# A gated layer and soft mixture of experts on 8 cores: x loaded first, an f32 attention product summed in one bank, and norms of mu from squares over a second copy of mu

**Trace summary.** The page is one execution under the profiler, slowest core; times in us unless marked ns, Lnnn a source line. Parts: engine busy times, 40 slices in busy tenths (PEclk is TensorE's granted clock), DMA queues, the critical chain, the costliest instruction groups (busy, mean ns, idle before and its releaser), DMA issues.

```text
span 215.9 us, 2675 instructions; the slowest of 8 cores (211.6 to 215.9 us)
## 1 busy us (share of the span) xinstructions
PE 173.7 (80%) x857; PEld 141.4 (65%) x857; DVE 150.7 (70%) x290; ACT 101.5 (47%) x218; POOL 115.6 (54%) x122
## 2 busy tenths in 40 slices
PE   0010663689798997999979999799999899999993
PEld 0000441466686885788868887688888688879782
DVE  2388999999998677344997976764618756669522
ACT  2059469039143624126737767132594323855320
POOL 1049797279765957101946687703289223333770
PEclk9999996599999998899997999999999999999998
DMA  6889800000002000082051005511010211110312
GB/s 159 237 288 370 296 11 2 0 0 0 3 2 85 12 0 9 0 296 93 0 190 58 0 0 137 215 39 49 2 52 0 97 49 52 50 49 3 94 52 97
DMA packets 6237, 16.98 MB, mean 79 GB/s; under 512 B 1088, under 2 KB 1088, under 8 KB 5200
## 3 DMA queue, kind: packets, MB, share of 16 engines
q1 hardware_dynamic: 6224, 16.81, 24.0%
HBM read 16.29 MB, written 0.52 MB: 78 GB/s over the span
## 4 chain that ended last, share of the span: by engine, by line
PE 45%; DVE 25%; ACT 13%; issue 8%; DMA 4%; POOL 3%; SPq 1%; ACTq 0%; DVEq 0%; POOLq 0%
PE bank_logits L1027 16%; PE bank_acc L1027 12%; DVE wT_lo L765 4%; DMA x_own<-x 4%; DVE wts_lo L302 3%; PE bank_turn L1027 3%; PE bank_slots L1147 2%; ACT rows L516 2%; ACT mu_squares L572 2%; PE bank_turn L1132 2%; PE bank_acc L1089 2%; ACT wts_hi L559 2%; DVE wts_hi L840 2%; PE bank_z L1027 2%; DVE rows L823 2%
## 5 line engine op out<-in xcount | busy, mean ns | idle before, releaser
L430 POOL TENSOR_SCALAR w_hi<-w_raw 128x512 fp32r<-128x512 f32 x16 | 10.7, 668 | 36.4 <-PE bank_acc L1027 36.3
L1027 PE MATMUL bank_logits<-uT_hi,wts_hi 128*128 128x512 f32 x56 | 23.2, 414 | 2.8 <-DVE wts_lo L302 2.8
L1027 PE MATMUL bank_logits<-uT_hi,wts_lo 128*128 128x512 f32 x56 | 22.7, 405 | 0.0
L1027 PE MATMUL bank_logits<-uT_lo,wts_hi 128*128 128x512 f32 x56 | 22.5, 401 | 0.0
L432 POOL TENSOR_TENSOR w_lo<-w_raw,w_hi 128x512 fp32r<-128x512 f32 x16 | 21.1, 1320 | 1.3
L416 POOL TENSOR_TENSOR mu_squares<-mu_squares 128x1024 f32<-128x1024 f32 x4 | 9.6, 2404 | 21.5 <-ACT mu_squares L572 21.5
L296 POOL TENSOR_TENSOR wts_lo<-wts_raw,wts_hi 128x512 fp32r<-128x512 f32 x15 | 20.2, 1360 | 1.1 <-ACT wts_hi L559 1.1
L602 ACT ACTIVATE e_hi<-bank_turn 128x512 fp32r<-128x512 f32 x16 | 9.5, 591 | 22.8 <-PE bank_turn L1132 22.8
L1089 PE MATMUL bank_acc<-wT_hi 128*128 128x512 f32 x28 | 10.2, 528 | 10.8 <-ACT wT_hi L532 10.8
L559 ACT ACTIVATE wts_hi<-wts_raw 128x512 fp32r<-128x512 f32 x32 | 18.3, 619 | 0.0
L789 DVE TENSOR_TENSOR l_scaled<-bank_logits,inv_bc 128x512 f32<-128x512 f32 x14 | 9.6, 687 | 11.3 <-PE bank_logits L1027 11.3
(11 more groups left out here) (193 smaller groups left out, 532.8 us busy)
## 6 DMA issues: line engine op xcount, KB each, us to landing
wts_raw<-w SPq DMA_DIRECT2D x4, 1024.0 KB, 11.2
wts_raw<-mu SPq DMA_DIRECT2D x4, 1024.0 KB, 8.4
w_raw<-w SPq DMA_DIRECT2D x16, 256.0 KB, 2.6
rows<-ctx_w SPq DMA_DIRECT2D x4, 256.0 KB, 4.0
b_bc<-b SPq DMA_DIRECT2D x4, 256.0 KB, 11.8
x_own<-x SPq DMA_DIRECT2D x2, 256.0 KB, 7.4
x_rest<-x SPq DMA_DIRECT2D x2, 256.0 KB, 7.1
out<-x_own SPq DMA_DIRECT2D x2, 256.0 KB, 2.1
```

What stands on the lines that cost most here:

```text
L430: nc.gpsimd.tensor_scalar(w2_hi[:, e % W2_SLOTS, :], w2_raw[:, e % 2, :], 1.0, 1.0, ALU.mult, ALU.mult).then_inc(w2_hi_done, 1)
L1027: ins = nc.tensor.matmul(dst, a, c, start=start and n == 0, stop=stop and n == len(passes) - 1, skip_group_check=not check)
```

**Timings so far.**

- median of 3 runs: 216.99 us
- the profiled execution's own time: 217.73 us
- its span, slowest core (core 4): 215.9 us
- TensorE busy / VectorE busy: 173.7 us (80%) / 150.7 us (70%)
- ScalarE busy / GpSimd busy: 101.5 us (47%) / 115.6 us (54%)
- VectorE busy in 20 to 30, 30 to 40, 40 to 50, 50 to 60 us: 9.77, 9.93, 9.19, 9.76 us
- TensorE busy in the same stretches: 6.07, 2.93, 8.82, 8.91 us
- granted TensorE clock in the same stretches, share of full: 1.00, 0.69, 0.80, 1.00

**Task.**

```
xq = quant_dequant_act_1x128(layernorm(x))         # fp8 e4m3 rounding, one scale per token and 128 channels
wq = quant_dequant_weight_128x128(ctx)             # one scale per 128x128 block
x  = x + tanh(g_xattn) * einsum(xq, wq)
v  = layernorm(x); x_ln = layernorm(v) * gamma + beta
logits   = (x_ln / |x_ln| * scale) . (mu / |mu|)   # |mu| over D, for each expert and slot
dispatch = softmax over tokens; combine = softmax over all 16*128 slots
h   = gelu(dispatch' . x_ln . W1 + b1)
out = x + tanh(g_ffn) * combine . (h . W2 + b2)
```

**Modification.** The loads are reordered (x's first tile ahead of ctx, ctx in two loads, x and ctx laid out by partition on the host, gamma and beta as one vector, the three scalars as one). The rounded x is scaled back before the product, and ctx is no longer split, so the product of a tile is four f32 matmuls into one bank and has one `gate`. Adding and taking the magic number of all eight tiles is VectorE's. The statistics of x are all taken by VectorE's batch-norm instructions. A second copy of mu, laid out with slots on the partitions, is loaded for every group (1 MB each), squared in place on ScalarE with an accumulated sum, and clamped on GpSimd. The orders of all engines' programs are changed to match.

```diff
-            for t in range(NT):
-                sp.dma_start(rows[:, t, :], ctx_w[t * P:(t + 1) * P, :]).then_inc(ctx_in[t], 16)
-            sp.dma_start(x_tile(0), x[0:P, :]).then_inc(x_in[0], 16)
+            sp.dma_start(x_tile(0), x[:, 0:D]).then_inc(x_in[0], 16)
+            for i in range(2):
+                pair = slice(i * KD // 2, (i + 1) * KD // 2)
+                sp.dma_start(w_rows[:, pair, :], ctx_w[:, pair, :]).then_inc(ctx_in[i], 16)
...
+            def load_mu_rows(g):
+                if g >= 1:
+                    sp.wait_ge(mu_sq_done, g * G)
+                sp.dma_start(mu_row[:, :, :], mu_rows[g]).then_inc(mu_row_in, 16)
...
-            def product(t, k):
...
-                nc.tensor.matmul(dst, xT[:, t % 2, k, :], wT_hi[:, k, :], start=True, stop=False)
-                nc.tensor.matmul(dst, xT[:, t % 2, k, :], wT_lo[:, k, :], start=False, stop=True).then_inc(prod_done, 1)
+            def product(t, ks=tuple(range(KD))):
...
+                for k in ks:
+                    if t == 0:
+                        pe.wait_ge(w_hat_done, k + 1)
+                    ins = nc.tensor.matmul(PRODUCT_BANKS[t % 2][:, :], xT[:, t % 2, k, :], row(k), start=k == 0, stop=k == KD - 1)
...
-                nc.vector.scalar_tensor_tensor(x_tile(t), PRODUCT_BANKS[n % len(PRODUCT_BANKS)][:, :], attn_scale[:, t, k:k + 1], x_tile(t),
-                                               ALU.mult, ALU.add).then_inc(x1_done, 1)
+                nc.vector.scalar_tensor_tensor(x_tile(t), PRODUCT_BANKS[t % 2][:, :], tgx[:, :], x_tile(t), ALU.mult, ALU.add).then_inc(x1_done, 1)
...
-            def low_weights(k):
-                dve.wait_ge(wT_hi_done, k + 1)
-                for nb in range(D // P):
-                    cols = slice(nb * P, (nb + 1) * P)
-                    ins = nc.vector.scalar_tensor_tensor(wT_lo[:, k, cols], row(k)[:, cols], dequant[:, k, nb:nb + 1],
-                                                         wT_hi[:, k, cols].bitcast(F32), ALU.mult, ALU.subtract)
-                ins.then_inc(wT_lo_done, 1)
...
+            def round_rows(n):
+                make_magic(n)
+                add_magic(n)
+                take_magic(n)
...
-                nc.scalar.activation(mu_squares[:, cols], wts_raw[:, place, cols], ACT.Square).then_inc(mu_sq_done, 1)
+                nc.scalar.activation(mu_row[:, j, :], mu_row[:, j, :], ACT.Square, accum_out=mu_sumsq[:, e:e + 1]).then_inc(mu_sq_done, 1)
...
-            def sum_squares(g):
-                pool.wait_ge(mu_sq_done, (g + 1) * KD)
-                sq = mu_squares
-                link.then(nc.gpsimd.tensor_tensor(sq[:, 0:2 * W], sq[:, 0:2 * W], sq[:, 2 * W:4 * W], ALU.add))
-                nc.gpsimd.tensor_tensor(sq[:, 0:W], sq[:, 0:W], sq[:, W:2 * W], ALU.add).then_inc(mu_sum_done, 1)
...
             def warm_up(products):
 
 
-                pe.wait_ge(wT_hi_done, KD // 2)
                 for n in range(products):
-                    nc.tensor.matmul(bank["acc0"][:, :], wT_hi[:, 0, 0:P], wT_hi[:, 0, :], start=True, stop=True)
+                    nc.tensor.matmul(bank["acc0"][:, 0:P], ones[:, :], ident[:, :], start=True, stop=True)
...
             low_w1(pool, nc.gpsimd, 1, 1)
+            root(1, 1, var_done, rstd_done)
             low_w1(pool, nc.gpsimd, 1, 2)
+            low_w1(pool, nc.gpsimd, 1, 3)
+            low_w1(pool, nc.gpsimd, 2, 0)
             low_w1(pool, nc.gpsimd, 2, 1)
+            low_w1(pool, nc.gpsimd, 2, 2)
             low_w1(pool, nc.gpsimd, 2, 3)
```

More of the change, by code:

```diff
@@ L38, with flamingo_half @@
 LOGIT_ROOM = 60.0
[L41 to L43 removed]
+def flamingo_half(nc, x, ctx_w, knobs, gains, mu, mu_rows, w1, b1, w2, b2, out):
+    E, H, D = w2.shape
+    N = x.shape[1] // D * P
     KD, NT, NG = D // P, N // P, E // G
@@ L109, in flamingo_half @@
         x_own = sb("x_own", [P, OT, D])
+        x_rows = sb("x_rows", [P, NT, D])
+        gains_bc = sb("gains_bc", [P, 2, D])
         b1_bc = sb("b1_bc", [P, 2, W])
@@ L116, in sb1 @@
                 return first.enter_context(nc.sbuf_tensor(name, shape, dt))
-            wT_hi, wT_lo = sb1("wT_hi", [P, KD, N], F32R), sb1("wT_lo", [P, KD, N], F32R)
-            xT = sb1("xT", [P, 2, KD, P], F32R)
+            w_rows = sb1("w_rows", [P, KD, N])
+            xT = sb1("xT", [P, 2, KD, P])
+            magic = sb1("magic", [P, 2, D])
             x_rest = sb1("x_rest", [P, NT - OT, D])
-            magic = sb1("magic", [P, NT, D])
-            rows = sb1("rows", [P, NT + 1, D])
-            gam, bet = sb1("gam", [P, D]), sb1("bet", [P, D])
         e_hi, e_lo = sb("e_hi", [P, 2, NT, S], F32R), sb("e_lo", [P, 2, NT, S], F32R)
@@ L140, in row @@
         def row(n):
-            return rows[:, n if n <= NT else n - NT - 1, :]
+            return w_rows[:, n, :] if n < NT else x_rows[:, n - NT, :]
         def by_block(ap):
@@ L158, in flamingo_half @@
         consts_in, gains_in, b2_in = sem("consts_in"), sem("gains_in"), sem("b2_in")
-        ctx_in = [sem(f"ctx_in{t}") for t in range(NT)]
-        x_in = [sem(f"x_in{t}") for t in range(NT)]
+        ctx_in = [sem(f"ctx_in{i}") for i in range(2)]
+        x_in = [sem(f"x_in{t}") for t in range(NT - 1)]
         w1_in = [sem(f"w1_in{g}") for g in range(NG)]
         mu_in = [sem(f"mu_in{g}") for g in range(NG)]
+        mu_row_in = sem("mu_row_in")
         b1_in = [sem(f"b1_in{i}") for i in range(2)]
@@ L165, in flamingo_half @@
         out_written = [sem(f"out_written{t}") for t in range(OT)]
-        wT_hi_done, wT_lo_done = sem("wT_hi_done"), sem("wT_lo_done")
+        w_hat_done, x_hat_done = sem("w_hat_done"), [sem(f"x_hat_done{t}") for t in range(NT)]
         consts_done, tanh_done, shift_done = sem("consts_done"), sem("tanh_done"), sem("shift_done")
@@ L274, in scale_rows, with scale_back @@
             scaled_blocks(eng, n, quant).then_inc(q_scaled[n], 1)
[L276 to L291, removed]
+        def scale_back(engine, eng, t):
+            engine.wait_ge(q_rounded[NT + t], 1)
+            scaled_blocks(eng, NT + t, dequant).then_inc(x_hat_done[t], 1)
         def low_w1(engine, eng, g, k):
@@ L353, in _ @@
             load_mu(0)
+            load_mu_rows(0)
             load_b1(0)
             load_b1(1)
-            for n in range(NT, 2 * NT):
-                sp.wait_ge(q_rounded[n], 1)
             load_w2(0)
             load_w2(1)
-            sp.wait_ge(turned, len(TURNS))
-            sp.wait_ge(squares_done, NT)
             sp.dma_start(b2_raw[:, :], b2).then_inc(b2_in, 16)
@@ L368, in _ @@
             load_mu(2)
+            load_mu_rows(2)
             load_w2(2)
@@ L392, in root @@
                 nc.gpsimd.tensor_tensor(rstd[:, which, t:t + 1], stat[:, which, t, 7:8], mhalf[:, 0:1], ALU.pow).then_inc(done, 1)
[L394 to L404, removed]
             def inverse_length(t):
@@ L455, in _ @@
-            add_magic(pool, nc.gpsimd, 5)
-            x_mean(3)
-            low_w1(pool, nc.gpsimd, 1, 0)
[L458 to L462, removed]
+            root(0, 1, x_var_done, x_rstd_done)
+            low_w1(pool, nc.gpsimd, 0, 0)
+            low_w1(pool, nc.gpsimd, 0, 1)
+            root(1, 0, var_done, rstd_done)
@@ L523, in keep, with weights_back, tokens_back @@
                 if what == "x" and t >= 2:
-                    act.wait_ge(prod_done, (t - 1) * KD)
+                    act.wait_ge(prod_done, t - 1)
                 nc.scalar.activation(hi, src, ACT.Copy).then_inc(turn_hi_done, 1)
-            def keep_weights(k):
+            def weights_back(k):
                 act.wait_ge(q_rounded[k], 1)
                 for nb in range(D // P):
-                    cols = slice(nb * P, (nb + 1) * P)
-                    ins = nc.scalar.activation(wT_hi[:, k, cols], row(k)[:, cols], ACT.Copy, scale=dequant[:, k, nb:nb + 1])
-                ins.then_inc(wT_hi_done, 1)
+                    a = row(k)[:, nb * P:(nb + 1) * P]
+                    ins = nc.scalar.activation(a, a, ACT.Copy, scale=dequant[:, k, nb:nb + 1])
+                ins.then_inc(w_hat_done, 1)
+            def tokens_back(t):
+                act.wait_ge(q_rounded[NT + t], 1)
+                for kb in range(KD):
+                    a = row(NT + t)[:, kb * P:(kb + 1) * P]
+                    ins = nc.scalar.activation(a, a, ACT.Copy, scale=dequant[:, NT + t, kb:kb + 1])
+                ins.then_inc(x_hat_done[t], 1)
             def tanh_gains():
-                act.wait_ge(consts_in, 16 * 3)
-                nc.scalar.activation(tgx[:, :], gx[:, :], ACT.Tanh).then_inc(tanh_done, 1)
-                nc.scalar.activation(tgf[:, :], gf[:, :], ACT.Tanh).then_inc(tanh_done, 1)
+                act.wait_ge(consts_in, 16)
+                nc.scalar.activation(tgx[:, :], gx, ACT.Tanh).then_inc(tanh_done, 1)
+                nc.scalar.activation(tgf[:, :], gf, ACT.Tanh).then_inc(tanh_done, 1)
             def keep_lengths():
@@ L628, in _ @@
-            keep_weights(1)
+            weights_back(0)
+            weights_back(1)
```

(181 more changed lines are left out.)

254 lines of the change are left out of this document (68 added, 186 removed).

**Outcome.** The edit cost 9.7% of the run time.

The changed kernel is slower: 1.097 times the time before, 95% interval 1.091 to 1.104. It took 237.73 to 238.05 us, 238 in what follows, against 216.75 us (median of four) before. Two of its four timed runs (244.72 and 246.04 us), in which some cores ran at a clock of 0.84 where the others had 0.93, are left out of the comparison. The profiled execution took 237.73 us, with a span of 235.9 us on its slowest core, core 7.

The account below looks back on a forecast made before the run. VectorE was taken to bound the kernel up to about 45 us, then TensorE, through the loop too. A loop 5 to 6 us earlier plus 1 to 2 us from mu's norms made 7 us: 210 us, range 204 to 216.5 us.

Parts of the forecast that it names:

- with small gaps: From the first project at 49.74 us to the twelfth's end at 95.3 us, TensorE bounds the kernel, nearly without waiting.
- The first project 10 us earlier: Front of the kernel: the first project comes near 40 us, 10 us earlier, through less VectorE work and x's earlier arrival.
- VectorE 7 us lighter in the front: Nearly all ahead of the first project: ctx's split and twelve gates go, magic steps and statistics come, 7 us less.
- GpSimd paces the low parts of W1, the third group ready near 49 us, 2 us of waits: Twelve low parts take 16.5 us, so the second and third project wait, taking back about 2 us of the ten.
- f32 products at 0.9 us, 3.5 us in all: On TensorE, 0.9 us for 0.46 per product; the eight of the last two tiles add 3.5 us.
- The sum: Loop 5 to 6 us earlier, allowing for closed gaps and waits, plus 1 to 2 us from mu's norms: 7 us.
- The wait for the lengths stays: The matmul pair at 84.35 us still waits, as GpSimd reaches the lengths behind two low parts of mu.
- 1 to 2 us from mu's norms: In the loop the norms' matmuls and sums go, ScalarE still spends 2.1 us of squares per group; 1 to 2 us gained.
- The named way to the other side: Half clock at the f32 products and added engine delays put the first project at 48 us: 220 us; no separate chance.

Follow-up runs that it names:

- the fuller reordering: Changed kernel with only the front's orders mended more widely on VectorE, ScalarE and GpSimd for x's third and fourth tiles and W1's third group: 228.35 us, 1.050.

**Why the prediction was wrong.**

Forecast were 210 us and a gain; measured were 238 us and a loss of 21 us.

**The main cause.** The changed programs put work on x's last two tiles behind evictions of projects (the reading of a project's result out of its bank) that it does not need, and the high parts of W1's third group behind the scaling of the third of these tiles, so TensorE, VectorE and ScalarE wait for each other in turn. TensorE's waits between its first and twelfth project rose from 3.4 to 22.0 us, and two projects behind such gaps ran at a granted clock of 0.50 and took 4.5 us more. With nothing changed but the place of the fourth tile's steps the kernel took 226.3 us instead of 238; with the high parts of W1's third group moved as well, 224.8 us. So 13 of the 21 us came back with every operation kept (as ratios to the kernel before, from 1.097 to 1.033). The remaining 8 us are read from the trace of that last kernel and were not removed by any run: its stretch of projects is 61.0 us long against 45.4 us before. Waits make up 13.1 us of it against 3.4 us, the third project still took 5.3 us at a clock of 0.50 instead of 2.7, and the longer product accounts for 3.2 us. Of these 15.6 us, 9 are offset by an earlier first project (44.6 us) and a shorter loop (116.9 us). With the product made short in that order the kernel took 221.6 us, 3.2 us less.

**The step that failed.** The prediction took over from the trace before that TensorE bounds the kernel from the first project on, "with small gaps", and added durations of work. For waits behind the first project it allowed 2 us, for GpSimd, and none for x's tiles. Small gaps were right before because the order kept every tile's rounding ahead of its need: the third tile was rounded at 48.5 us, ahead of the first project, and the fourth one's steps ran between gates while TensorE had projects to do. The diff rewrites exactly these orders, and the prediction did not follow x's third and fourth tiles through them. In the new program of VectorE the fourth tile's statistics (`x_stats(3)`) stand behind the low part of the second turned tile. That waits for ScalarE's high part of it, which stands behind the third project's eviction (`split_y(0, 2)`), and so for the third project; TensorE too turns that tile only then. VectorE stood idle for 13.57 us there, and TensorE later waited 8.1 us for the fourth tile. No busy time shows it.

**The first project 10 us earlier.** It came 3.4 us earlier (46.3 us; 44.6 to 47.0 us in the three runs that left the work up to there as it was). x's first tile landed at 7.8 us, but VectorE took it up between the maxima of ctx, and the scales of ctx were ready at 17.6 us where before they were at 13.2 us. The rounding of all four tiles of ctx on VectorE then set the pace, and three f32 products ahead of the first turned tile took 4.49 us, at a reduced clock (0.60 in 40 to 44 us).

**VectorE 7 us lighter in the front.** Right in kind: it was busy 33.9 us in the first 50 against 39.2 us, 5.3 us less. But VectorE soon had idle time that nobody could use, 13.57 us of it in one piece.

**GpSimd paces the low parts of W1, the third group ready near 49 us, 2 us of waits.** Its twelve low parts took 16.3 us, as forecast (16.5). But the third group was ready at 62.4 us, because its high parts stood behind the third tile's scaling on ScalarE and came at 56.4 to 60 us. GpSimd itself was idle for 5.7 us before them. The waits for it were 2.2 us at the second project and 5.0 us at the third.

**f32 products at 0.9 us, 3.5 us in all.** Right: 0.86 us each at full clock, 3.2 us for eight of them. The Trainium skill (FP8 and Floating Point Precision, "TensorE Precision Notes") states four passes for true fp32; the trace shows two records for each product, 0.86 us together, close to four times the 0.23 us of an fp32r matmul of the same size. With each f32 matmul of the product replaced by one fp32r matmul, and nothing else changed, the kernel took 233.4 us, 4.6 us less. TensorE's clock was lower there in the first project, which took 2 us longer; even with these the products would not come to half of the 21 us.

**The sum.** 10 less 2 less 3.5 is 4.5 us; the forecast had the loop 5 to 6 us earlier, "allowing a little for closed gaps and waits". No row gives that rest, and the gaps did not close but grew by 18.6 us.

**The wait for the lengths stays.** It grew from 1.1 to 2.8 us, and GpSimd did reach it behind two low parts of mu.

**1 to 2 us from mu's norms.** Right: on the kernel before, the new way of taking them alone gave 0.9% (0.5 to 1.2%), 215.9 us.

**The named way to the other side** (clock at half as the products begin, first project at 48 us, 220 us) had the reduced clock in the products right and the place of the loss wrong: it was behind the first project, which came at 46.3 us, not ahead of it.

**What to carry to other kernels.**

Where engines run fixed programs and a diff reorders them, follow each piece of independent work (here a tile of x and a group of W1) through the new orders and ask at each engine what stands in front of it and what that waits for; sums of busy time cannot show a ring of waits. Put a step whose inputs are long there ahead of every step that waits for another engine, and never a waiting step ahead of ready ones: a 0.55 us root in the wrong place idled GpSimd for 4.87 us. Where part of a change is a gain by itself (here the norms, 2 us), measure it alone before the whole is judged.

**What the runs showed of the hardware that was not expected.**

VectorE's `tensor_scalar` over 128x512 f32 in SBUF took 1.40 us instead of 0.43 us, and its `tensor_tensor` 1.63 instead of 0.69 us, while GpSimd ran subtractions one after another, and GpSimd's own took 1.47 us (8.84 us for six) instead of 1.27 us. A VectorE instruction that reads one input from a PSUM bank, 0.69 us, was not touched. So bringing GpSimd's work forward is not free even where GpSimd is idle: with W1's high parts moved alone the third tile's rounding took 5.3 us instead of 2.3, in the fuller reordering 6.3 us.

TensorE's clock was lower where its work was made less. With one fp32r matmul in place of each f32 product in the changed kernel, the granted clock was 0.50 from 36 to 48 us, where with the f32 products it averaged 0.84, and the project behind them took 5.05 us instead of 2.98. The same was seen in the kernel with the fourth tile's steps and W1's high parts moved, 0.50 against 0.93.
